# Depthwise 3x3 convolution of an attention layer: two of nine taps of one channel tile move from TensorE to VectorE, and the tile leaves in one store

### What is the reference?

```
qkv = einsum('oc,bchw->bohw', w_qkv, gn(x))          # 576 channels
qkv = depthwise_conv3x3(qkv, w_dw, padding=1)        # one 3x3 filter per channel
q, k, v = split(qkv, 3, axis=1)                      # 192 channels each
attn = softmax(normalize(q) @ normalize(k)^T * temperature)   # per head, 48 x 48
x = x + w_proj @ (attn @ v)
```

### What was edited?

TensorE runs taps 0 to 6 of tile 3 in place of 0 to 8. ScalarE copies the result out with three instructions: the first 512 pixels of all 128 partitions, then each half of the partitions of the second 512 pixels to the other half, so that SBUF holds the tile in order. VectorE then adds taps 7 and 8 in SBUF; the statistics of the next image stand between the two, where there are any. The store of the tile waits for VectorE and is one transfer. The reuse of the tile's input buffer waits for VectorE too.

```diff
+PE_TAPS = 7
 def conv_store(b, j, s):
-    sp.wait_ge(d3_evac, b * NBLK + j * 2 + (s + 1))
+    sp.wait_ge(v3_done, (b * NBLK + j * 2 + (s + 1)) * (9 - PE_TAPS))
     sp.wait_ge(t4_evac, b * NBLK + j * 2 + (s + 1))
...
-    cs = [col_of(j, s), col_of(j, s, HALF)]
-    sp.dma_start(v_dram[bb, 0:CA, at(cs[0], HALF)]..., acc[:, s, 3, 0:HALF]).then_inc(v_stored[s], 16)
-    for r in range(2):
-        sp.dma_start(v_dram[bb, 64 * r:64 * r + 64, at(cs[1], HALF)]...,
-                     acc[64 - 64 * r:128 - 64 * r, s, 3, HALF:BLK]).then_inc(v_stored[s], 16)
+    sp.dma_start(v_dram[bb, 0:CA, c]..., acc[:, s, 3, :]).then_inc(v_stored[s], 16)
...
 def d3_evac_of(b, j, s):
     act.wait_ge(d3_ready, b * NBLK + j * 2 + (s + 1))
-    ge(act, v_stored[s], (b * HB + j) * 48)
-    nc.scalar.activation(acc[:, s, 3, :]..., ps[:, 0:2, :], ACT.Copy).then_inc(d3_evac, 1)
+    ge(act, v_stored[s], (b * HB + j) * 16)
+    nc.scalar.activation(acc[:, s, 3, 0:HALF], ps[:, 0, :], ACT.Copy)
+    nc.scalar.activation(acc[0:64, s, 3, HALF:BLK], ps[64:128, 1, :], ACT.Copy)
+    nc.scalar.activation(acc[64:128, s, 3, HALF:BLK], ps[0:64, 1, :], ACT.Copy).then_inc(d3_evac, 1)
...
 def step(j, s, first=False, last=False, normed=None):
...
+    ge(act, v3_done, n16 * (9 - PE_TAPS) - (9 - PE_TAPS))
...
 def taps_of_3(j, s):
...
-    for tap in range(9):
+    for tap in range(PE_TAPS):
...
-                  pbuf[k, s, 3, ...], start=tap == 0, stop=tap == 8)
+                  pbuf[k, s, 3, ...], start=tap == 0, stop=tap == PE_TAPS - 1)
...
+def last_taps(b, j, s, between=None):
+    n16 = b * NBLK + j * 2 + s
+    a = acc[:, s, 3, :].rearrange("p (r w) -> p r w", w=W)
+    dve.wait_ge(d3_evac, n16 + 1)
+    for tap in range(PE_TAPS, 9):
+        dy, dx = tap // 3, tap % 3
+        if tap > PE_TAPS:
+            if between is not None:
+                between()
+            dve.wait_ge(v3_done, n16 * (9 - PE_TAPS) + (tap - PE_TAPS))
+        nc.vector.scalar_tensor_tensor(out=a, in0=pbuf[:, s, 3, dy:dy + RB, dx:dx + W],
+                                       scalar=dwc[:, 3, tap:tap + 1], in1=a,
+                                       op0=ALU.mult, op1=ALU.add).then_inc(v3_done, 1)
...
 def plain(j, s):
     conv_taps(b, j, s, 0, 5)
     if y1:
         proj(b - 1, j - 1, s, False)
     conv_taps(b, j, s, 5, 8)
-    if has_next:
-        x_stats(b + 1, j, s)
+    last_taps(b, j, s, (lambda: x_stats(b + 1, j, s)) if has_next else None)
```

More of the change, by code:

```diff
@@ L194, in build @@
         tr_done, tr_evac, gr_done = sem("tr_done"), sem("tr_evac"), sem("gr_done")
+        v3_done = sem("v3_done")
         v_stored = [sem("v_stored0"), sem("v_stored1")]
@@ L319, in conv_store @@
                                  ).then_inc(v4_stored[s], 16)
-                cs = [col_of(j, s), col_of(j, s, HALF)]
-                sp.dma_start(v_dram[bb, 0:CA, at(cs[0], HALF)].rearrange("a p n -> (a p) n"), acc[:, s, 3, 0:HALF]).then_inc(v_stored[s], 16)
-                for r in range(2):
-                    sp.dma_start(v_dram[bb, 64 * r:64 * r + 64, at(cs[1], HALF)].rearrange("a p n -> (a p) n"),
-                                 acc[64 - 64 * r:128 - 64 * r, s, 3, HALF:BLK]).then_inc(v_stored[s], 16)
+                sp.dma_start(v_dram[bb, 0:CA, c].rearrange("a p n -> (a p) n"), acc[:, s, 3, :]).then_inc(v_stored[s], 16)
             def proj_load(b, ra, rb, j, s, alone=False):
@@ L370, in v_complete @@
                 for s in range(2):
-                    sp.wait_ge(v_stored[s], b * (48 * HB) + 48 * HB)
+                    sp.wait_ge(v_stored[s], b * (16 * HB) + 16 * HB)
                     sp.wait_ge(v4_stored[s], b * (32 * HB) + 32 * HB)
@@ L679, in d3_evac_of @@
                 act.wait_ge(d3_ready, b * NBLK + j * 2 + (s + 1))
-                ge(act, v_stored[s], (b * HB + j) * 48)
-                nc.scalar.activation(acc[:, s, 3, :].rearrange("p (a n) -> p a n", a=2), ps[:, 0:2, :], ACT.Copy).then_inc(d3_evac, 1)
+                ge(act, v_stored[s], (b * HB + j) * 16)
+                nc.scalar.activation(acc[:, s, 3, 0:HALF], ps[:, 0, :], ACT.Copy)
+                nc.scalar.activation(acc[0:64, s, 3, HALF:BLK], ps[64:128, 1, :], ACT.Copy)
+                nc.scalar.activation(acc[64:128, s, 3, HALF:BLK], ps[0:64, 1, :], ACT.Copy).then_inc(d3_evac, 1)
             def norm_sqrt(b):
@@ L699, in image @@
                 ge(act, t4_done, b * NBLK - 1)
+                ge(act, v3_done, (b * NBLK - 1) * (9 - PE_TAPS))
                 nc.scalar.activation(pbuf[:, 0, :, 0, :], zt[:, :].rearrange("p (t w) -> p t w", w=PW), ACT.Copy)
@@ L1076, in taps_of_3 @@
                                 last = mm(ps[o:o + 64, h, :], taps3[k, tap, :],
-                                          pbuf[k, s, 3, dy + 4 * h:dy + 4 * h + 4, dx:dx + W], start=tap == 0, stop=tap == 8)
+                                          pbuf[k, s, 3, dy + 4 * h:dy + 4 * h + 4, dx:dx + W], start=tap == 0, stop=tap == PE_TAPS - 1)
                     last.then_inc(d3_ready, 1)
@@ L1387, in conv_taps @@
                                                        op0=ALU.mult, op1=ALU.add).then_inc(dw_chain, 1)
+            def last_taps(b, j, s, between=None):
[8 more added lines that the diff above has]
+                        dve.wait_ge(v3_done, n16 * (9 - PE_TAPS) + (tap - PE_TAPS))
+                    nc.vector.scalar_tensor_tensor(out=a, in0=pbuf[:, s, 3, dy:dy + RB, dx:dx + W], scalar=dwc[:, 3, tap:tap + 1], in1=a,
+                                                   op0=ALU.mult, op1=ALU.add).then_inc(v3_done, 1)
             def then(i, name, b):
@@ L1460, in image @@
                 conv_taps(b, 0, 0, 5, 8)
-                if has_next:
-                    x_stats(b + 1, 0, 0)
+                last_taps(b, 0, 0, (lambda: x_stats(b + 1, 0, 0)) if has_next else None)
                 if past:
@@ L1484, in image @@
                 conv_taps(b, 0, 1, 6, 8)
-                if has_next:
-                    x_stats(b + 1, 0, 1)
+                last_taps(b, 0, 1, (lambda: x_stats(b + 1, 0, 1)) if has_next else None)
                 middle(dve, b, slots_of)
@@ L1502, in image, with both_stats @@
                 conv_taps(b, J, 0, 5, 8)
-                if has_next:
+                def both_stats():
                     x_stats(b + 1, J, 0)
                     x_stats(b + 1, J, 1)
+                last_taps(b, J, 0, both_stats if has_next else None)
+                if has_next:
                     x_aggregate(b + 1)
@@ L1520, in image @@
                 conv_taps(b, J, 1, 5, 8)
+                last_taps(b, J, 1)
             images(dve, image)
```

### What does the profiler show before the change?

The page is one execution under the profiler, slowest core; times in us unless marked ns, Lnnn a source line. Parts: engine busy times, 40 slices in busy tenths (PEclk is TensorE's granted clock), DMA queues, the critical chain, the costliest instruction groups (busy, mean ns, idle before and its releaser), DMA issues. The chain is left out here.

```text
span 9574.4 us, 206430 instructions
## 1 busy us (share of the span) xinstructions
PE 9136.4 (95%) x69680; PEld 4248.0 (44%) x69680; DVE 8672.1 (91%) x8697; ACT 6598.1 (69%) x7136; POOL 2201.8 (23%) x3200
## 2 busy tenths in 40 slices
PE   6999999999999999999996499999999999999999
PEld 3444444444444444444442244444444444444444
DVE  6988888888889888998884699999999999999998
ACT  3554545444454454444451499999999999999998
POOL 0000000000000000000000155555555555555555
PEclk9999999999999999999998799999999999999999
DMA  3225656555555565555447355555555555555544
GB/s 111 69 73 153 170 146 169 161 152 167 149 162 163 150 166 159 158 158 145 138 141 265 109 127 127 125 126 127 125 127 126 127 127 126 125 127 127 126 124 109
DMA packets 706828, 1331.57 MB, mean 139 GB/s; under 512 B 129296, under 2 KB 424148, under 8 KB 706096
## 3 DMA queue, kind: packets, MB, share of 16 engines
q1 hardware_dynamic: 642800, 1220.63, 46.8%
q0 software_dynamic: 61632, 102.15, 3.9%
q10 hardware_dynamic: 1792, 0.01, 0.0%
HBM read 817.67 MB, written 504.57 MB: 138 GB/s over the span
## 5 line engine op out<-in xcount | busy, mean ns | idle before, releaser
L1385 DVE SCALAR_TENSOR_TENSOR acc<-pbuf,dwc,acc 128x1024 f32<-128x1024 f32 x3072 | 3719.5, 1279 | 555.3 <-ACT acc L750 555.1
L894 PE MATMUL ps<-t0b,w 64*64 64x456 f32 x10656 | 2235.2, 547 | 111.3 <-ACT t0b L826 107.7
L894 PE MATMUL ps<-zb,w3h 64*64 64x456 f32 x10656 | 2219.0, 548 | 2.7 <-issue 2.7
L894 PE MATMUL ps<-zb,w 64*64 64x456 f32 x10656 | 2217.7, 542 | 0.0
L894 PE MATMUL ps<-t2b,w3t 64*64 64x456 f32 x10656 | 2185.7, 542 | 0.0
L1630 DVE SCALAR_TENSOR_TENSOR zb<-xr,cur,ps 128x1368 f32<-128x1368 f32 x888 | 1451.5, 1635 | 39.9 <-PE ps L894 21.3
L1636 DVE SCALAR_TENSOR_TENSOR zb<-t1b,cur,zb 128x1368 f32<-128x1368 f32 x888 | 1453.7, 1637 | 0.0
L894 PEld LDWEIGHTS ps<-t0b,w 64*64 64x64 f32 x10656 | 824.8, 132 | 1300.7 <-issue 1290.6
L826 ACT ACTIVATE t0b<-xr,cur 128x1368 f32<-128x1368 f32 x888 | 1346.3, 1516 | 72.4 <-POOL w3t L584 72.4
L894 PEld LDWEIGHTS ps<-zb,w 64*64 64x64 f32 x10656 | 924.1, 133 | 1022.3 <-issue 1006.0
L842 ACT ACTIVATE t2b<-ps,cur 128x1368 f32<-128x1368 f32 x888 | 1244.1, 1401 | 46.5 <-PE ps L894 18.9
(11 more groups left out here) (186 smaller groups left out, 10971.0 us busy)
## 6 DMA issues: line engine op xcount, KB each, us to landing
xr<-x_scratch SPq DMA_DIRECT2D x740, 342.0 KB, 4.8
x_scratch<-yxa SPq DMA_DIRECT2D x110, 1536.0 KB, 5.8
x_scratch<-yxb SPq DMA_DIRECT2D x220, 384.0 KB, 8.1
sxa<-in_x_dram SPq DMA_DIRECT2D x128, 512.0 KB, 5.3
v_scratch<-acc SPq DMA_DIRECT2D x512, 128.0 KB, 2.6
yxa<-in_x_dram SPq DMA_DIRECT2D x128, 512.0 KB, 6.4
va<-v_scratch SPq DMA_DIRECT2D x128, 512.0 KB, 7.3
xd<-x_scratch SPq DMA_DIRECT2D x740, 85.5 KB
```

Of the source, the lines that this page charges most:

```text
L894: return nc.tensor.matmul(o, l, r, start=start, stop=stop, **kw)
L1385: nc.vector.scalar_tensor_tensor(out=a, in0=pbuf[:, s, t, dy:dy + RB, dx:dx + W], scalar=dwc[:, t, TAPS[n]:TAPS[n] + 1], in1=a, op0=ALU.mu ...
```

### What were the times without the change?

| | |
|---|---|
| device time, median of 3 runs (lowest to highest) | 9580.53 us (9579.16 to 9583.57) |
| profiled execution: its own time, its span | 9576.15 us, 9574.4 us |
| TensorE matmul busy, whole span | 9136.4 us (95%) |
| VectorE busy | 8672.1 us (91%) |
| ScalarE busy | 6598.1 us (69%) |
| GpSimd busy | 2201.8 us (23%) |
| first layer, 2000 to 2500 us: TensorE, VectorE, ScalarE busy | 487.17, 451.50, 252.54 of 500 us |
| granted TensorE clock in that stretch | 1.00 of full speed |

### What was expected?

TensorE was taken to bound the first layer's slots before, VectorE after. 112 slots at 0.9 us give 101 us and the first image about 6 us: 9580 - 107 = 9473 us, predicted as 9475 us, range 9420 to 9530 us.

### Did it help?

Run time went down by 1.1%.

| | device time, median (lowest to highest) |
|---|---|
| before | 9579.85 us (9574.92 to 9583.57), 4 runs |
| after | 9473.15 us (9470.8 to 9476.27), 4 runs |

The ratio is 0.9889, 95% interval [0.9872, 0.9906]: 107 us or 1.1% faster. The profiled execution after spans 9472.1 us.

A forecast was written before the change was run, and what follows sets the result against it.

The forecast's parts named there:

- TensorE sets the pitch before: First layer, 128 slots: TensorE, busy 487.17 of 500 us, sets the 38.0 us pitch, and VectorE idles 4.2 us a slot.
- Two taps less give 1.9 us: TensorE, each slot: nine taps cost 8.7 us, so dropping two gives back 1.9 us.
- The copy in three pieces gives 0.8 us back, and TensorE waits for it: ScalarE's copy grows from 1.02 to an estimated 1.8 us; TensorE, waiting behind it, loses 0.8 us a slot, giving 36.9 us.
- VectorE takes over as the limit: Inner slots: VectorE's pitch becomes 38.0 - 3.2 idle + 2.4 new work = 37.2 us, just above TensorE's 36.9 us.
- The inner slots gain 0.8 to 1.0 us: First layer's inner slots: each gets 0.8 to 1.0 us shorter; 112 slots at 0.9 us give 101 us.
- The image ends are absorbed: Image ends: VectorE comes later with the next norm, but its 15.2 us of idle time there absorb most of it.
- The first image was to gain 6 us: First image, which has no projection: about 6 us more gain, on top of the 101 us.
- The single store has slack: Store of the tile: one transfer with a later start, claimed to have slack; no time was charged for it.

### Why was the prediction right in its time and wrong in its limit?

**The cause of the measured outcome.** The change makes the kernel 107 us faster, 9579.85 to 9473.15 us, because TensorE, which sets the pitch of the first layer's 128 slots, has less to do, and it gains only half of that because ScalarE's copy in three pieces makes TensorE wait. Each effect was measured alone. With two of the nine taps left out and nothing else changed the kernel took 9355.11 us, 228 us less. With all nine taps kept and only the copy in three pieces (and the single store) it took 9697.63 us, 115 us more. The sum, 113 us faster, is the measured 107 us within the scatter. The two taps that VectorE took over cost the inner slots nothing: with and without them the pitch is 37.43 us, and the whole kernel took 9473.15 us with them and 9479.46 us without. (In that difference small effects at the image ends and in the second layer cancel; in the first image alone the two taps cost 3.4 us.) In the traces the same sum reads, for one inner slot, 1.71 us less in the tap matmuls, 0.91 us more from the start of the copy to the next piece, pitch 38.24 to 37.43 us.

**TensorE sets the pitch before: right.** Taking TensorE's taps away moved the pitch by their full length, 38.24 to 36.51 us.

**Two taps less give 1.9 us: mis-sized.** They gave 1.71 us. The prediction divided the group's busy time by the slots, 8.7 us for nine taps. That time holds about 1 us in which the first tap matmuls run at the same time as the last ones of the projection (both on 64-by-64 quarters, from 2128.15 us on in the trace before), and this share stays when taps are removed. Where no projection runs, in the first image, all 72 records of the nine taps took 7.96 us:

```profile
379.57 7.96 PE L894 MATMUL ps<-pbuf,taps 64*64 64x512 f32 x72
```

In an image with a projection the stretch of 70 tap matmuls took 8.30 us and that of 54 took 6.59 us, 0.107 us for each of the 16 records that went. The marginal cost, not the mean, was wanted.

**The copy in three pieces gives 0.8 us back, and TensorE waits for it: right in mechanism, small by 0.1 us.** It gave 0.91 us back. The estimate added up three times 0.60 us and left out that a single copy overlaps the next instruction by 0.1 us: before, the copy of 1.02 us was followed by the next piece 0.92 us after its start, while the three pieces start 0.61 us apart and overlap nothing. A piece with 64 partitions takes 0.59 us and one with 128 takes 0.60 us. The Trainium skill, ScalarE: Activation LUTs, What ACT_TABLE_LOAD costs, puts an ACTIVATE with immediate operands at 186 ns and 0.833 ns per column. By that, as an estimate, 512 columns are 613 ns and 1024 columns are 1039 ns, and the trace agrees within 15 ns, with 598 and 1024 ns. A piece with half of the partitions is no shorter, so three pieces go through 1536 columns in place of 1024 and pay the fixed part three times in place of once.

**VectorE takes over as the limit: wrong, the step that failed.** The prediction gave VectorE a pitch of its own of 37.2 us and TensorE one of 36.9 us. Measured, it is the other way round: TensorE's with the long copy is 37.43 us, and VectorE's is 36.69 us, taken from the changed kernel with the copy back in one piece, where it no longer waits for ScalarE in an inner slot. Three errors of size turned the order over. TensorE's pitch started from one interval of 38.0 us where two neighbours average 38.24 us; its gain was 0.2 us too large and its loss 0.1 us too small (38.24 - 1.71 + 0.91 = 37.44 us); and VectorE's idle time was averaged over all slots after taking out only the long waits at image ends (3.2 us), where an inner slot before had 3.5 to 3.8 us with its three waits (38.24 - 3.7 + 2.4 = 36.9 us). What shows it: with VectorE's added taps taken away the kernel got no faster and the pitch did not fall below 37.43 us; with the copy in one piece in place of three the kernel took 9393.04 us, 80 us less. Only in the first image was VectorE at its limit after the change: it had no idle time there, and that image gained 0.7 us.

The Trainium skill, Perfetto Trace Analysis, Identifying the Most-Contended Engine, says to optimize the engine with the highest occupancy first, while warning that matmul busy time is a poor measure of how close TensorE is to its roofline. From 2000 to 2500 us after the change VectorE is busy for 482.61 us and TensorE for 475.70 us, so occupancy points to VectorE. The runs do not bear this out: all of its added work could go without the kernel getting faster, and the wait that could be shortened lay on ScalarE, busy for 264.36 us.

**The inner slots gain 0.8 to 1.0 us: right,** 0.81 us, but by errors that cancel: the forecast pitch of 37.2 us was 0.2 us below the measured 37.43 us, and so was the 38.0 us that it was taken from below the 38.24 us. As the price of its own engine each forecast was off, 36.9 us for TensorE too low by 0.5 us and 37.2 us for VectorE too high by 0.5 us.

**The image ends are absorbed: right from the second image on, wrong for the first.** Images two to seven gained 15.9 us each, 5.4 us of it around their ends, and VectorE's idle time there fell from 15.19 to 7.54 us. The first image was to gain 6 us and gained 0.7 us: with no projection to add, the slots are 32.6 to 32.9 us long and VectorE, at 32.9 us, has no idle time left, so TensorE waited 4.90 us for its statistics at the end. The slots together gained about 113 us, and about 9 us were lost behind the last one, which the prediction did not have. About 6 us of these lie in the second layer, whose instructions did not change: it took 4266 us in both kernels with VectorE's two taps and 4256 to 4260 us in the four without, and why is not known.

**The single store has slack: in keeping with the runs, not tested alone.** The store changed together with the copy in one run. In the trace after, all of ScalarE's idle time ahead of the copy, 721.5 us in 115 slots, ended with TensorE's taps and none with a store. With the single store kept and the copy in one piece the kernel took 9393.04 us, 38 us more than the 9355.11 us with seven taps, three stores and no taps on VectorE. TensorE's waits for VectorE at the image ends account for much of these 38 us; what the store adds to them was not measured alone.

So the time, forecast as 9475 us, came out at 9473.15 us partly by luck: the gain per slot was right, by errors that cancel, while the engine named as the new limit was not; and the images gained more than forecast while time was lost behind the last slot. It matters for what one would do next. By the prediction more work off TensorE was pointless; by the runs the next 80 us lie in ScalarE's copy. (The kernel that shows this is no finished one: with the copy in one piece the second 512 pixels stay crossed between the partition halves.)

### What carries over to other kernels?

When work moves off the limiting engine, price the helper instructions that the move adds on a third engine, and look at who waits right behind them: a half-idle engine can sit on the path for one instruction per loop. To size a removal, use the marginal time of a stretch at two lengths, and take a loop's pitch over many turns. Before naming the new limit, compare each engine's gapless pitch in an inner slot; a busy share of 97% with one short wait left in each slot is not yet the limit.

### What did the hardware show that was not expected?

**A clock that falls after a longer wait, now and then.** With one copy TensorE waits 0.7 to 0.8 us a slot for ScalarE, and the granted clock is 1.00 in every inner slot. With three pieces it waits 1.63 to 1.73 us, and a few slots take 1.5 us more than the others: 5 of 128 in the kernel after, 7 without VectorE's taps, 8 with nine taps on TensorE. In all twenty the mean granted clock of the slot is 0.95 to 0.96, where it is 1.00 in other inner slots. The wait is longer in every second slot, and all twenty have the longer one, 1.71 to 1.73 us; none has the shorter one, 1.63 to 1.65 us. In one slot looked at closely the granted clock was 1.00 up to the wait and 0.54 to 0.60 in the 4 us behind it, mostly the lower of the two levels (1.2 GHz in place of 2.4), and a stretch of three transposes took 0.85 us in place of 0.49 us. In the kernel after the slots sum to about 7.5 us. Why a wait of 1.73 us does this in some slots and not in most of the others stays open.

**The pieces of the copy did not overlap.** Two pieces of ScalarE's copy started 0.61 us apart with 0.59 to 0.60 us each, where the single copy and the instruction behind it overlapped by 0.1 us. Neither the shorter length nor the 64 partitions are the reason by themselves: in the trace after, a copy of 512 columns and the instruction behind it overlap by 0.1 us, and so does an instruction on 64 partitions with the one ahead of it.

```profile
2124.80 0.60 ACT L758 ACTIVATE acc<-ps 128x512 f32<-128x512 f32 x1 [4.31 <-PE ps L896]
2125.29 1.05 ACT L666 ACTIVATE sqj<-acc 128x1024 f32<-128x1024 f32 x1
...
3108.43 0.64 ACT L701 ACTIVATE pbuf<-zt 128x520 f32<-128x520 f32 x1 [2.52 <-DVE acc L1387]
3108.98 0.30 ACT L702 ACTIVATE p<-zt 64x130 f32<-64x130 f32 x1
```

Both of these pairs begin at the same partition, 0. The second and third piece of the copy read from or write to partition 64 on where the instruction ahead of them used partition 0, or the reverse, and so does the transposed piece behind the third. That this is the reason is a reading of one trace; no run tested it.
